# Cross attentions ranked without a gap, and the context's projections for layers two and three begun during the first top-k scores

## The chip, the cores and the metric

The kernel runs on the eight cores of one Trainium2 chip. Each core has its own engines: TensorE (PE; PEld is its loading of weights), VectorE (DVE), ScalarE (ACT), GpSimd (POOL) and SyncE (SP, which issues the DMAs here). A batch of 16 samples is split two to a core, and the cores exchange nothing. The metric is the device time of the slowest core in microseconds.

## The reference

Four blocks are applied in sequence to `x` (16 samples, 256 tokens, 128 channels, 16 heads of 8). The context has 1601 tokens per sample. Cut to what matters:

```python
x = L0(x, cond, ctx)                        # mixture of experts over an evidence attention
# L1: windowed self attention, top-k cross attention, SwiGLU
x = x + g1 * self_attn(ln(x))               # windows of 64 tokens, rolled by 32
q = ln(x) @ w_q;  k, v = ctx @ w_kv         # 16 heads
scores = q @ k.T / sqrt(8)                  # 256 x 1601 per head
top_s, top_i = top_k(scores, 16);  o = softmax(top_s) @ v[top_i]
x = x + g2 * (o @ w_co);  x = x + g3 * swiglu(ln(x))
# L2: self attention, plain cross attention over ctx, GELU feed-forward
# L3: plain cross attention over ada_ln(ctx)
```

So each sample has three cross attentions over 1601 context tokens: one with top-k, two plain ones.

## The kernel before

Six phases run one after the other; the last, `net`, holds everything from layer one's self attention on, for both samples (b = 0 and 1), and is the one that the change touches.

**Lanes and steps.** A lane is a line of attentions. Lane `x` has six instances in the order a = 0 to 5: top-k for b 0 and 1, the first plain cross attention for b 0 and 1, the second for b 0 and 1. Each instance has four steps g of four heads, so the steps of the lane are x0 to x23 (n = 4a + g). Lane `s` has the four self attentions.

**One step of lane x.** A `fill` is PE writing scores into PSUM (L1041). In a top-k step there are eight tiles of 128 x 1601 scores; one tile takes four PSUM banks, and there is room for one tile at a time. DVE reads it twice (`red`: MAX8 at L1297, MATCH_REPLACE8 at L1301) and takes a second MAX8 of the rest from SBUF (`second`, L1317). In a plain step there are 26 fills, each with a maximum by DVE (`red`, L1311). Then `known` makes each row's shift, `split` on POOL cuts it into three bf16 parts (L980 to L986), `shiftT` turns them on PE (L1049), `shiftC` copies them on ACT (L1188), and `shiftD` is a DMA that puts them into the rows of the queries. Only then come 26 `st` pieces (PE computes the scores anew, transposed and shifted, L1060). ACT takes the exponential of each (`exp`, L1209); in a top-k step ACT first compares (`below`, L1196) and PE masks (`mask`, L1068). PE weighs the values after every four pieces (`pv`, L1085), into one bank.

**Buffers.** The keys of a step have one buffer per g, so `kload` for step n waits for the last `st` of step n - 4. The values have a single buffer: `vload` of an instance (L883, L885) waits for the last `pv` of the instance before.

**The side items.** The keys and values of the context for the two plain cross attentions are made in 28 items j, seven for each layer and sample, of 256 context tokens each: `sidein` (SP loads), `side` (PE, L1167 and L1170), `sidea` (ACT copies, L1269 to L1271), `sidel` (POOL), `sidem` (ACT, L1278), `sidelo` (POOL) and `sidekeep` (SP stores, L938 and L941). There are two sets of buffers: `sidea` of item j waits until the stores of item j - 2 have landed.

**What sets the order.** `plan` lists every piece as a task with an engine, a duration, the tasks it follows with a lag, and a rank. `arrange` plays the tasks through once, before the kernel is built: at each turn it takes the engine whose next task can start soonest, and of that engine's tasks that could start within 0.1 us of it the one of the lowest rank. The result is one fixed order per engine. On the chip each engine works through its list in order, and a piece that has to wait holds up everything behind it on that engine. Ranks in lane x are `base + g` with small offsets: fills rank from `base + g - 1.45`, `st` and `exp` from `base + g`. Self attentions and the small work of a sample (norms, projections, feed-forward) have ranks from -1000, so they go first. The plan books 2.2 us from a side store's issue to its landing, 6.0 us for a load of the values.

## Time and profile before

| what | value |
|---|---|
| median of three runs | 1164.04 us (1159.78 to 1164.05) |
| profiled execution, its own time | 1159.9 us |
| its span, slowest core (core 6) | 1158.0 us |
| spans of the eight cores | 1144.3 to 1158.0 us |
| PE busy | 938.6 us (81%) |
| DVE busy | 757.5 us (65%) |
| ACT busy | 659.6 us (57%) |
| side items, first and last DMA issued | 202.2 and 372.7 us |
| top-k tiles on DVE, first and last start | 289.1 and 709.9 us |

The span runs from the first to the last instruction of one core. Busy shares are means over stages with different limits, so they are read stage by stage in what follows. The clock of PE is shown as the share that was granted: 1.00 is 2.4 GHz, 0.50 is 1.2 GHz.

### The profile page before, as it was taken

The numbers are of one execution on the slowest core, as the hardware profiler recorded it, in microseconds if no ns is written. First come the engines' busy times: TensorE is split into PE (matmuls) and PEld (weight loads), VectorE is DVE, ScalarE is ACT, GpSimd is POOL, SyncE is SP. The second block draws the span as 40 slices with busy tenths as digits, with TensorE's granted clock in tenths as the row PEclk, the third lists the DMA queues.
The fourth block names the chain that finished last, engine by engine and source line by source line (L and its number), as shares of the span: only waits on it lengthen the run. The fifth ranks groups of instructions, "written<-read, shape, count | busy, mean of one in ns | idle before, by whom it ended". The sixth has DMA issues, their size and how long they took to land.

```text
span 1158.0 us, 17670 instructions; the slowest of 8 cores (1144.3 to 1158.0 us)
## 1 busy us (share of the span) xinstructions
PE 938.6 (81%) x6385; PEld 507.5 (44%) x6414; DVE 757.5 (65%) x1234; ACT 659.6 (57%) x1252; POOL 118.5 (10%) x341
## 2 busy tenths in 40 slices
PE   5664987468556877777878887998999999999997
PEld 4442865346333332323433332454555455455453
DVE  0353501233788899999778998656666876786870
ACT  0332221244325685765455787885794786787686
POOL 0110001333434000000000000001100000000000
PEclk9956986656755796877666899798897997999898
DMA  3598700653432011102020211034133233214000
GB/s 100 140 174 222 151 18 1 170 133 94 96 102 73 1 38 38 24 15 70 0 81 1 59 38 39 2 71 112 25 80 70 59 71 77 54 43 102 12 2 6
DMA packets 75096, 77.10 MB, mean 67 GB/s; under 512 B 10139, under 2 KB 66651, under 8 KB 72883
## 3 DMA queue, kind: packets, MB, share of 16 engines
q1 hardware_dynamic: 75010, 75.97, 28.0%
q8 instruction: 52, 0.85, 0.3%
q14 instruction: 34, 0.28, 0.1%
HBM read 51.97 MB, written 23.78 MB: 65 GB/s over the span
## 4 chain that ended last, share of the span: by engine, by line
PE 42%; DVE 18%; DMA 7%; ACT 6%; issue 5%; SPq 3%; POOL 1%; another core or an unknown queue 0%; DVEq 0%; ACTq 0%; POOLq 0%
PE net_psum L1041 11%; PE net_psum L1085 11%; PE net_psum L1060 11%; DVE net_rest L1301 6%; DVE net_top_a L1297 5%; DVE net_top_b L1317 4%; ACT net_probs L1209 4%; DMA k_cross<-net_side_parts 3%; PE net_psum L1068 1%; DVE net_partial L1311 1%; PE net_psum L1167 1%; DMA qs_cross<-net_shift_rows_x 1%; PE net_psum L1158 1%; PE net_psum L1144 1%; PE net_psum L1114 1%
## 5 line engine op out<-in xcount | busy, mean ns | idle before, releaser
L1209 ACT ACTIVATE net_probs<-net_psum,net_exp_bias_plain 128x512 f32<-128x512 f32 (+1 forms) x464 | 283.0, 687 | 63.3 <-PE net_psum L1060 61.3
L1311 DVE TENSOR_REDUCE net_partial<-net_psum 128x1 f32<-128x512 f32 (+1 forms) x416 | 253.6, 664 | 70.9 <-PE net_psum L1041 70.0
L1041 PE MATMUL net_psum<-ks_cross,qs_cross 75*128 75x512 bf16 (+1 forms) x768 | 220.1, 376 | 29.8 <-DVE net_rest L1301 24.8
L1060 PE MATMUL net_psum<-qs_cross,ks_cross 75*128 75x256 bf16 (+1 forms) x1248 | 222.0, 290 | 21.9 <-ACT net_probs L1209 13.7
L1085 PE MATMUL net_psum<-net_probs,net_values_x 128*32 128x256 f32 (+1 forms) x2496 | 186.9, 418 | 14.6 <-ACT net_probs L1209 12.9
L1060 PEld LDWEIGHTS net_psum<-qs_cross,ks_cross 75*128 75x128 bf16 (+1 forms) x1248 | 112.7, 103 | 129.0 <-ACT net_probs L1209 64.7
L1209 ACT ACTIVATE net_probs<-net_psum,net_exp_bias_topk 128x512 f32<-128x512 f32 (+1 forms) x208 | 133.8, 685 | 59.7 <-PE net_psum L1068 42.6
L1196 ACT ACTIVATE net_below<-net_psum 128x512 bf16<-128x512 f32 (+1 forms) x208 | 115.6, 596 | 35.6 <-PE net_psum L1060 35.5
L1297 DVE MAX8 net_top_a<-net_psum 128x8 f32<-128x1601 f32 x64 | 116.7, 1824 | 25.7 <-PE net_psum L1041 25.5
L1041 PEld LDWEIGHTS net_psum<-ks_cross,qs_cross 75*128 75x128 bf16 x768 | 68.5, 105 | 118.7 <-DVE net_partial L1311 34.0
L1317 DVE MAX8 net_top_b<-net_rest 128x8 f32<-128x1601 f32 x64 | 116.9, 1826 | 1.7
L1301 DVE MATCH_REPLACE8 net_rest<-net_top_a,net_psum 128x1601 f32<-128x1601 f32 x64 | 116.3, 1817 | 0.0
L1085 PEld LDWEIGHTS net_psum<-net_probs,net_values_x 128*32 128x32 f32 (+1 forms) x2496 | 69.1, 116 | 94.6 <-ACT net_probs L1209 47.5
L1068 PE MATMUL net_psum<-net_below,neg_ident_bf_sb 128*128 128x512 bf16 (+1 forms) x179 | 75.6, 448 | 11.2 <-ACT net_below L1196 7.6
L1167 PE MATMUL net_psum<-net_side_in,w_ctx_sb 128*128 128x256 f32 (+1 forms) x56 | 27.1, 582 | 44.3 <-ACT net_side_rows L1271 28.7
L1269 ACT ACTIVATE net_side_parts<-net_psum,cols_sb 128x256 bf16<-128x256 f32 (+1 forms) x28 | 12.7, 454 | 81.3 <-DMA k_cross<-net_side_parts 64.5
L980 POOL CAST net_shift_parts_x<-net_stat_x 128x8 bf16<-128x8 f32 x24 | 4.5, 189 | 485.4 <-DVE net_stat_x L1336 261.2
L1311 DVE TENSOR_REDUCE net_stat_s<-net_psum 128x2 f32<-128x512 f32 (+1 forms) x48 | 30.4, 686 | 26.4 <-PE net_psum L1041 25.1
L1068 PEld LDWEIGHTS net_psum<-net_below,neg_ident_bf_sb 128*128 128x128 bf16 (+1 forms) x208 | 19.7, 104 | 58.0 <-ACT net_below L1196 41.6
L1041 PE MATMUL net_psum<-ks_self,qs_self 79*128 79x128 bf16 (+1 forms) x128 | 24.7, 361 | 13.1 <-issue 4.4
L1167 PEld LDWEIGHTS net_psum<-net_side_in,w_ctx_sb 128*128 128x128 f32 x56 | 13.0, 288 | 50.1 <-issue 45.9
L1060 PE MATMUL net_psum<-qs_self,ks_self 79*128 79x128 bf16 (+1 forms) x128 | 24.6, 348 | 4.4 <-DMA qs_self<-net_shift_rows_s 3.7
(255 smaller groups left out, 960.7 us busy)
## 6 DMA issues: line engine op xcount, KB each, us to landing
ks_cross<-k_cross SPq DMA_DIRECT2D x72, 300.2 KB
net_values_x<-v_cross SPq DMA_DIRECT2D x6, 864.0 KB
k_cross<-net_side_parts SPq DMA_DIRECT2D x24, 192.0 KB
qs_cross<-q_parts SPq DMA_DIRECT2D x24, 150.0 KB, 7.0
v_cross<-net_side_rows SPq DMA_DIRECT2D x24, 144.0 KB
q_parts<-w_mod_sb SPq DMA_DIRECT2D x15, 192.0 KB, 2.2
q_parts<-w_first_sb SPq DMA_DIRECT2D x15, 192.0 KB, 2.3
qs_self<-q_parts SPq DMA_DIRECT2D x16, 150.0 KB, 3.2
```

What stands on the lines that cost most here:

```text
L1041: last = pe.matmul(out[:, at:at + c1 - c0], qs[l][g][0:rows_q, h, qt * 128:qt * 128 + 128], ks[l][g][0:rows_q, h, c0:c1], start=True, stop ...
L1060: last = pe.matmul(bank("st", l, n, u)[0:p, i * width:(i + 1) * width], ks[l][g][0:rows_q, h, c * 128:c * 128 + p], qs[l][g][0:rows_q, h, ...
L1068: pe.matmul(bank("st", l, n, u)[0:p, :], neg_ident[:, 0:p], below[:, nth("below", l, n, u) % 3, :], start=False, stop=True, skip_group_che ...
L1085: last = pe.matmul(out[32 * h:32 * h + 32, q0:q0 + width], values[l][0:p, head:head + 32], probs[0:p, at, h * width:(h + 1) * width], star ...
L1167: pe.matmul(out[:, 0:n], w["ctx"][:, 2 * layer, :], side_in[j % SIDE][:, 0:n], start=True, stop=True)
L1196: act.activation(below[0:p, at % 3, :], bank("st", l, n, u)[0:p, :], ACT.Relu, scale=-1e20).then_inc(below_ready, 1)
L1209: act.activation(probs[0:p, slot["probs", l, n, c][0], q0:q0 + BANK], bank("st", l, n, u)[0:p, :], ACT.Exp, bias=exp_bias["topk" if kind = ...
L1269: act.activation(side_parts[i][:, 0, 0:n], bank("side", j)[:, 0:n], ACT.Identity, bias=bias)
L1297: dve.max(top_a[:, n % 2, i, :], s_ps).then_inc(first_ready, 1)
L1301: dve.match_replace(rest[:, at % 2, :], top_a[:, n % 2, i, :], s_ps, -3e38).then_inc(s_free[l], 1)
L1311: dve.tensor_reduce(out, psum[:, first_bank, 0:k * width].rearrange("p (k n) -> p k n", k=k), AX.X, ALU.max, negate=True).then_inc(s_free[ ...
L1317: dve.max(top_b[:, n % 2, i, :], rest[:, at % 2, :]).then_inc(seconds_ready, 1)
```

## The change

The change edits `plan` alone; no instruction is added or removed. The base rank of an instance in lane x becomes `QUADS * a` (0, 4, 8, ...) in place of `10 * a`, so the ranks of one instance's last step and of the next instance's first step now meet. All side items get rank 8 in place of 500 + j, and the plan lets the load of item j begin only after fill j + 4 of the top-k tiles. That dependency exists in the plan alone: the kernel itself waits for no fill there. A few durations of the plan are shortened, which can alter the order too.

```diff
-        base = -1000 + 10 * (0 if layer == 0 else 3) + b + 5 if l == "s" else 10 * a
+        base = -1000 + 10 * (0 if layer == 0 else 3) + b + 5 if l == "s" else QUADS * a
...
-                    add("PE", ("fill", l, n, i), 0.23 if kind == "cross" else 0.5, after, rank,
+                    add("PE", ("fill", l, n, i), 0.22 if kind == "cross" else 0.5, after, rank,
...
-                add("ACT", ("exp", l, n, u), 0.66, ready_at, rank, ("probs", ("probs", l, n, c)) if first else None, [("st", l, n, u)])
+                add("ACT", ("exp", l, n, u), 0.56, ready_at, rank, ("probs", ("probs", l, n, c)) if first else None, [("st", l, n, u)])
...
     for j, (layer, b, r, n) in enumerate(SIDE_ITEMS):
-        rank, part = 500 + j, n / T
-        add("SP", ("sidein", j), 0.06, [(("side", j - SIDE), 0.2)] if j >= SIDE else [], rank)
+        rank = B * QUADS
+        begun = ("fill", "x", *divmod(j + 4, HQ * QT))
+        add("SP", ("sidein", j), 0.06, [(begun, 0)] + ([(("side", j - SIDE), 0.2)] if j >= SIDE else []), rank)
```

The order of instructions shows it at three places. The lines of the changed kernel in `net` are one higher.

The first place is PE at the start of `net`, up to the scores of layer one's self attention (`ks_self`, `qs_self`); rows with `net_side_in` are side items. Before:

```order
L1167 MATMUL net_psum<-net_side_in,w_ctx_sb 128x256
L1170 MATMUL net_psum<-w_ctx_sb,net_side_in 128x128 x2
L1121 MATMUL net_psum<-ident_f_sb,w_mod_sb 128x128 x2
L1121 MATMUL net_psum<-ident_f_sb,w_first_sb 128x128 x2
L1167 MATMUL net_psum<-net_side_in,w_ctx_sb 128x256
L1170 MATMUL net_psum<-w_ctx_sb,net_side_in 128x128 x2
L1128 MATMUL net_psum<-w_mod_sb,w_rest_sb 128x256 x2
L1136 MATMUL net_psum<-w_rest_sb,w_mod_sb 128x128 x2
```

Of the side items 0 to 10 stand ahead of the first top-k fill there, and all the others by the middle of the second step's fills. The same place on PE in the changed kernel:

```order
L1122 MATMUL net_psum<-ident_f_sb,w_mod_sb 128x128 x2
L1122 MATMUL net_psum<-ident_f_sb,w_first_sb 128x128 x2
L1129 MATMUL net_psum<-w_mod_sb,w_rest_sb 128x256 x2
L1137 MATMUL net_psum<-w_rest_sb,w_mod_sb 128x128 x2
L1129 MATMUL net_psum<-w_first_sb,w_rest_sb 128x256 x2
L1137 MATMUL net_psum<-w_rest_sb,w_first_sb 128x128 x2
L1042 MATMUL net_psum<-ks_self,qs_self 128x128 x28
```

No side item is left ahead of the top-k fills; the first one now stands behind the fifth fill of x0.

The second place is PE where step x1 ends and x2 begins: the first fill of x3 (`ks_cross` on 128x512), the turn of x2's shift (`net_shift_parts_x`) and x2's first `st` and `mask` pieces. Before:

```order
L1041 MATMUL net_psum<-ks_cross,qs_cross 128x512 x3
L1041 MATMUL net_psum<-ks_cross,qs_cross 128x65
L1085 MATMUL net_psum<-net_probs,net_values_x 32x256 x4
L1096 MATMUL net_psum<-ident_f_sb,net_o_t_x 128x128 x2
L1049 MATMUL net_psum<-ident_bf_sb,net_shift_parts_x 24x128
L1041 MATMUL net_psum<-ks_cross,qs_cross 128x512 x3
L1041 MATMUL net_psum<-ks_cross,qs_cross 128x65
L1060 MATMUL net_psum<-qs_cross,ks_cross 128x256 x6
```

The same place on PE in the changed kernel, from the first fill of x3 on:

```order
L1042 MATMUL net_psum<-ks_cross,qs_cross 128x512 x3
L1042 MATMUL net_psum<-ks_cross,qs_cross 128x65
L1097 MATMUL net_psum<-ident_f_sb,net_o_t_x 128x128 x2
L1168 MATMUL net_psum<-net_side_in,w_ctx_sb 128x256
L1171 MATMUL net_psum<-w_ctx_sb,net_side_in 128x128 x2
L1168 MATMUL net_psum<-net_side_in,w_ctx_sb 128x65
L1171 MATMUL net_psum<-w_ctx_sb,net_side_in 65x128
L1050 MATMUL net_psum<-ident_bf_sb,net_shift_parts_x 24x128
L1168 MATMUL net_psum<-net_side_in,w_ctx_sb 128x256
L1171 MATMUL net_psum<-w_ctx_sb,net_side_in 128x128 x2
L1042 MATMUL net_psum<-ks_cross,qs_cross 128x512 x3
L1042 MATMUL net_psum<-ks_cross,qs_cross 128x65
```

Two side items more stand just above these rows, so a bunch of five (10 to 14) surrounds the turn of the shift; items 5 to 9, 15 to 19 and 20 to 23 stand in the same way around the turns of x1, x3 and x4; 24 and 25 stand around the turn of x7, and 26 and 27 ahead of x8's pieces. Items 0 to 4 follow one by one behind the fills of x0 and the first of x1. On ACT, at the same place in the changed kernel, the copies of two side items stand between the copy of the shift (`net_shift_rows_x`) and the first comparison of x2 (`net_below`), where before these two followed each other:

```order
L1189 ACTIVATE net_shift_rows_x<-net_psum 24x128
L1270 ACTIVATE net_side_parts<-net_psum,cols_sb 128x256
L1271 ACTIVATE net_side_value<-net_psum,cols_sb 128x256
L1272 ACTIVATE net_side_rows<-net_psum 128x32x8
L1270 ACTIVATE net_side_parts<-net_psum,cols_sb 128x65
L1271 ACTIVATE net_side_value<-net_psum,cols_sb 128x65
L1272 ACTIVATE net_side_rows<-net_psum 65x16x8
L1197 ACTIVATE net_below<-net_psum 128x512 x2
```

These copies are of items 12 and 13, and they wait for the stores of items 10 and 11. On SP the loads of items 12 to 15 now follow at once upon `kload` and `qload` of step x5.

The third place is PE where the instance a = 2 ends and a = 3 begins. Before, the rows from the last fills of x12 to its first `st` (the rest of a = 2, its `st` and `pv`, is all above them):

```order
L1041 MATMUL net_psum<-ks_cross,qs_cross 128x65 x4
L1041 MATMUL net_psum<-ks_cross,qs_cross 128x512
L1113 MATMUL net_psum<-w_rest_sb,net_o_norm_t_x 128x128
L1114 MATMUL net_psum<-rows_sb,ones_row 128x128
L1113 MATMUL net_psum<-w_rest_sb,net_o_norm_t_x 128x128
L1114 MATMUL net_psum<-rows_sb,ones_row 128x128
L1041 MATMUL net_psum<-ks_cross,qs_cross 128x512 x3
L1049 MATMUL net_psum<-ident_bf_sb,net_shift_parts_x 24x128
L1041 MATMUL net_psum<-ks_cross,qs_cross 128x512 x2
L1060 MATMUL net_psum<-qs_cross,ks_cross 128x256 x4
```

Between the last `st` of a = 2 and the first of a = 3 there are 16 fills and no `st`. The same place on PE in the changed kernel, from the last `st` of x11 (65 rows) and its last `pv` on:

```order
L1061 MATMUL net_psum<-qs_cross,ks_cross 65x256 x2
L1042 MATMUL net_psum<-ks_cross,qs_cross 128x512
L1086 MATMUL net_psum<-net_probs,net_values_x 32x256 x12
L1061 MATMUL net_psum<-qs_cross,ks_cross 128x256 x2
L1042 MATMUL net_psum<-ks_cross,qs_cross 128x512
L1061 MATMUL net_psum<-qs_cross,ks_cross 128x256 x2
L1042 MATMUL net_psum<-ks_cross,qs_cross 128x512
L1097 MATMUL net_psum<-ident_f_sb,net_o_t_x 128x128 x2
```

The fills of x12 and the turn of its shift now stand among the pieces of x11, and x12's first `st` follows right behind x11's last `pv`; x12's own first `pv` comes eight `st` later. The starts of a = 4 and a = 5 read alike.

## Rows read from the trace of the kernel before

**Rows 1.** The page's first part: span, busy time and share of PE.

```profile
span 1158.0 us, 17670 instructions; the slowest of 8 cores (1144.3 to 1158.0 us)
PE 938.6 (81%) x6385; PEld 507.5 (44%) x6414; DVE 757.5 (65%) x1234; ACT 659.6 (57%) x1252; POOL 118.5 (10%) x341
```

**Rows 2.** Busy time by stretch: length, engines in the header's order, clock, DMA.

```profile
core 6: us, PE busy (x) PEld busy (x) DVE busy (x) ACT busy (x) POOL busy (x), PEclk, DMA share, GB/s
289.00:347.00 58.00, 33.28 (x116) 22.35 (x115) 45.60 (x42) 17.67 (x51) 24.13 (x49) 0.65 0.43 98
347.00:399.00 52.00, 39.71 (x172) 15.74 (x176) 44.71 (x36) 30.70 (x65) 12.15 (x27) 0.60 0.15 43
399.00:541.00 142.00, 109.72 (x704) 42.44 (x712) 134.44 (x118) 97.17 (x175) 2.53 (x13) 0.82 0.15 32
760.00:880.00 120.00, 112.09 (x969) 62.53 (x969) 75.85 (x166) 83.74 (x152) 10.79 (x41) 0.90 0.32 79
870.00:884.00 14.00, 11.92 (x66) 5.26 (x64) 11.71 (x27) 2.41 (x6) 1.66 (x6) 0.70 0.63 144
```

**Rows 3.** Line L1297: ns min/median/max of one, first and last start.

```profile
L1297 DVE MAX8 net_top_a<-net_psum x64: 1800/1824/1835, 289.1 to 709.9; 128x8 f32<-128x1601 f32 x64
```

**Rows 4.** Timeline, sample 0: first norm (DVE), store of top-k queries (SP).

```profile
199.39 0.49 DVE L1379 BATCH_NORM_STATS2 net_stats<-X 128x6 f32<-128x128 f32 x2 [1.05 <-PEq L53]
278.70 1.48 SPq L920 DMA_DIRECT2D q_parts<-w_mod_sb  x3
```

**Rows 5.** Timeline, sample 1 in layer two: the same two events.

```profile
786.18 0.49 DVE L1379 BATCH_NORM_STATS2 net_stats<-X 128x6 f32<-128x128 f32 x2
840.97 1.50 SPq L920 DMA_DIRECT2D q_parts<-w_first_sb  x3
```

**Rows 6.** Instructions on `side_parts`: idle time before them by releaser (us, times).

```profile
  DMA k_cross<-net_side_parts: 64.5, 14
```

**Rows 7.** Busy time on `side_parts` (ACT, POOL), then on `side_in` (PE, PEld).

```profile
289.00:372.00 83.00, 15.14 (x36) 21.55 (x36) 0.60 0.38 92
...
199.00:372.00 173.00, 44.60 (x160) 35.66 (x160) 0.60 0.45 110
```

**Rows 8.** The chain: side stores, start and length; the first and last of six.

```profile
295.45 4.99 DMA k_cross<-net_side_parts
...
346.52 4.08 DMA k_cross<-net_side_parts
```

**Rows 9.** Timeline at x2: split of the shift (POOL), first comparison (ACT) and its idle time.

```profile
446.15 0.19 POOL L980 CAST net_shift_parts_x<-net_stat_x 128x8 bf16<-128x8 f32 x1 [45.84 <-DVE net_stat_x L1333]
...
452.04 1.08 ACT L1196 ACTIVATE net_below<-net_psum 128x512 bf16<-128x512 f32 x2 [4.30 <-PE net_psum L1060]
```

**Rows 10.** DMA issues: count, KB each, median us to landing.

```profile
qs_cross<-q_parts SPq DMA_DIRECT2D x24, 150.0 KB, 7.0
...
net_side_in<-ctx_turned SPq DMA_DIRECT2D x12, 128.0 KB, 2.6
```

**Rows 11.** Timeline at the end of a = 2: exponentials (ACT), load of values (SP).

```profile
865.59 6.08 ACT L1209 ACTIVATE net_probs<-net_psum,net_exp_bias_plain 128x512 f32<-128x512 f32 x10
...
872.83 0.39 SPq L883 DMA_DIRECT2D net_values_x<-v_cross  x1
...
883.90 1.27 ACT L1209 ACTIVATE net_probs<-net_psum,net_exp_bias_plain 128x512 f32<-128x512 f32 x2 [2.65 <-PE net_psum L1060]
```

**Rows 12.** The same stretch in three parts, columns as in group 2.

```profile
871.00:876.00 5.00, 4.17 (x41) 1.61 (x33) 4.80 (x11) 1.05 (x3) 0.00 (x0) 0.97 0.95 202
876.00:881.00 5.00, 4.81 (x13) 2.47 (x13) 3.39 (x11) 0.02 (x1) 1.07 (x6) 0.50 0.82 198
881.00:890.00 9.00, 7.95 (x28) 4.94 (x32) 4.41 (x9) 5.26 (x9) 0.59 (x1) 0.53 0.01 2
```

**Rows 13.** A wait of PE in layer two's self attention, and what followed it.

```profile
801.00:805.00 4.00, 0.78 (x16) 0.21 (x8) 0.96 (x3) 1.19 (x3) 0.00 (x0) 0.88 0.53 154
805.00:821.00 16.00, 15.80 (x83) 8.81 (x83) 10.37 (x19) 6.56 (x15) 3.84 (x20) 0.50 0.15 49
```

10 lines of the change are left out of this document (5 added, 5 removed).

## The prediction, made before the changed kernel ran

> **What bounds the kernel now.** I read the page's busy shares first. PE is busy for 81% of the span [rows 1], which says little, since the limit moves from stage to stage. So I cut `net` into stretches [rows 2]. From 399 to 541 us (steps x2, x3 and x4, 24 top-k tiles) DVE is busy for 134.4 of 142 us, or 5.6 us a tile: three passes of 1.8 us [rows 3] and little else. There DVE sets the pace, and 7.6 us of idleness remain, 2.5 a step. From 289 to 399 us (x0 and x1) the same work goes on, but DVE idles for 12.4 and 7.3 us. This is where the side items run: ACT waited 64.5 us, in 14 waits, for their stores to land [rows 6], and the chain of waits goes through those stores one after another [rows 8]. After 716 us PE is the bound: 112.1 of 120 us from 760 to 880. The exception is the start of each new plain cross attention, where from 870 to 884 us PE falls to 11.9 of 14 at a clock of 0.70 and ACT does almost nothing.
>
> All sums are against the profiled execution's own 1159.9 us; the median of the three runs is 4.1 us higher.
>
> **Term 1, the start: -24.5 us.** Sample 0 goes from its first norm at 199.39 to the store of its top-k queries at 278.70 [rows 4]: 79.3 us, with eleven side items ahead of the first top-k fill on PE and their waits on ACT, POOL and SP. Layer two has the same chain for sample 1 without side items: 786.18 to 840.97 [rows 5], 54.8 us, beside the cross attentions of sample 0. The difference is 24.5 us. The two are not equal (windows against whole rows, the other sample against a cross attention), so I allow 15 to 30. The first top-k tile should start near 265 us in place of 289.1 [rows 3]. Nothing else can begin the top-k earlier, and DVE is the bound behind it, so this shifts all that follows.
>
> **Term 2, steps x0 and x1: -14.7 us.** DVE's 12.4 and 7.3 us of idleness fall to the 2.5 a step of x2 to x4. In the new order x0 has items 0 to 4 one by one behind its fills, while ACT has no exponentials to do; I price that at nothing, its cover being the 5.6 us that DVE spends on each tile. If the cover fails, it costs what such items cost before, which is in the next term.
>
> **Term 3, the bunches: +22 us.** Items 5 to 23 come in four bunches around the turns of x1 to x4. No row of before shows such a bunch, so I take it from two sides.
>
> - *From below:* before, 18 items ran from 289 to 372 us (36 instructions on ACT, two of each item [rows 7]) and cost DVE the 14.7 us above, 0.82 each. Nineteen items make 15.6 us.
> - *From above:* the new order, read in sequence. SP issues a bunch's loads right behind `kload` and `qload` of step n + 4. A query load there lands after 7.0 us, an undisturbed side load after 2.6 [rows 10], so PE stands 4.4 us too long at that side item, with `shiftT`, the next fill and every `st` behind it. On ACT, two side copies stand ahead of the first comparison, and they wait for stores of the same bunch: one turn of the two buffers, 10.2 us (six stores from 295.45 to 346.52, five turns [rows 8]). The making of the shift covers 5.9 us of this anyway (446.15 to 452.04, of which ACT idled 4.3 at the end [rows 9]); 4.3 us stay. Together 8.7 a bunch, less the 2.5 us of slack that a step has: 6.2, or 25 for the four.
>
> A second turn in each bunch stands later among the exponentials, where it may or may not be caught up; for it I add 3 to the upper figure, which makes 28. The middle of 15.6 and 28 is 22. The ends for the range: 0 (all of it inside waits that are there already) and 82 (two whole turns for each of four bunches).
>
> **Term 4, items 24 to 27: +6.4 us.** They fall into the stretch that PE bounds. One item is 1.6 us of PE (44.6 us for 28 [rows 7]); before, that time lay in a stretch where PE waited. If PE has gaps there, as in 7.9 of the 120 us from 760 to 880, it is 0.
>
> **Term 5, three starts of a plain cross attention (a = 3, 4, 5): -9 us.** At each, ACT's exponentials pause from 871.67 to 883.90 [rows 11], since fills alone keep PE waiting for DVE. PE loses 2.1 us idle from 870 to 884 [rows 2], and its clock is at 0.50 and 0.53 from 876 to 890 [rows 12], so 2.5 and 4.2 us of its 14 are lost (half speed is 1.2 GHz). Together that is 8.8 us. With the fills spread among the pieces of the step before, this goes. But the next wait is ready: the values have one buffer. Their load is issued at 872.83 when the last `pv` is done [rows 11]; the DMA engines are 0.95 and 0.82 busy until 881 and at 0.01 after [rows 12], so it lands some 8.2 us after its issue. In the new order eight `st` pieces stand between that `pv` and the next, at ACT's pace of 0.61 us (ten in 6.08 [rows 11]) 4.9 us. PE then stands for 3.3 us, and the rest of its queue with it. Such a wait can cost the clock too: from 801 to 805 PE worked 0.8 of 4 us, and from 805 to 821 it ran at 0.50 [rows 13], which is 8 us. So a start gains 8.8 - 3.3 = 5.5 if the clock holds and loses 2.5 if it falls as long; I take 3, with a third of that clock loss. Three starts give -9, between -26 (no wait at all) and +7.
>
> The shortened durations matter only through the order, and are in these terms.
>
> The Trainium skill, "DMA: Bandwidth & Descriptors", section "Anatomy of one DMA — SWDGE (gpsimd) path", gives a transfer 2.0 us plus its bytes at 436 GB/s. By that the 864 KB of values would land after an estimated 4.0 us, ahead of the eight pieces, and a side store of 192 KB after 2.5; term 5 would be -26 and term 3 near 8. The rows here say 8.2 us for the values and 4.1 to 5.0 for a side store, so I do not go by it.
>
> **Sum.** -24.5 - 14.7 + 22 + 6.4 - 9 = -19.8, so 1140.1 us against the own time of 1159.9. The median of runs may lie a little higher as it does now; I say **1141 us**.
>
> **Rivals.**
>
> - *Transfers land as the plan books them* (2.2 and 6.0 us). For it: the plan leaves just that room. Against it: 4.1 to 5.0 and 8.2 in the rows, and 64.5 us of such waits. Bunches then cost 2 us each (items 5 to 23 as cheap as the slack of a step leaves them), and the starts gain 8.8 each: -24.5 - 14.7 + 8 + 6.4 - 26 = -50.8, so 1109 us. The page's rule above would lead here. Chance 0.16.
> - *The bunches eat what the start gives.* At 8.7 us a bunch with no slack taken off (35) and starts that gain nothing because the wait for the values replaces them: -24.5 - 14.7 + 35 + 6.4 = +2.2, so 1162 us, no change. For it: both waits are in the order in black and white. Against it: DVE idled little per item before. Chance 0.17.
> - *Slower: the two-deep buffers of the side items.* If a bunch lets both its turns of 10.2 us through to DVE, less 4.3 of ACT's idleness, 16 us each: -24.5 - 14.7 + 64 + 6.4 = +31, so 1191 us. Place: ACT's second pair of copies and PE's fills behind the masks of the same step. It decides against the kernel from (24.5 + 14.7 + 9 - 6.4) / 4 = 10.5 us a bunch. For it: fills do stand behind masks that wait for those copies. Against it: 18 items in a row cost only 14.7 us before. Chance 0.09.
> - *The forecast*, with 1123 to 1157 as its own range: chance 0.58.
>
> **How the numbers follow.** About 0.5% (5.8 us round the median of 1164.04) is what a measurement can tell here from no change: 1158.2 to 1169.9 us. Faster: 0.56 of the forecast and the first rival's 0.16, so 0.72. Same: 0.02 of the forecast and 0.14 of the second rival, so 0.16. Slower: 0.09 and 0.03 of the second, so 0.12. The range from 1103 to 1163 leaves out the slower rival, the upper part of the second and the lower tail of the first, some 0.18 together. The sum of all best ends (-30 - 14.7 + 0 + 0 - 26, 1089 us) and of all worst ones (-15 - 14.7 + 82 + 6.4 + 7, 1226 us) lie outside, since the terms would all have to err one way.
>
> **What would show it.** First MAX8 near 265 us (term 1). DVE idle for some 3 us in x0 (term 2). From x1 to x4 DVE idle for 6 to 9 us a step in place of 2.5, in waits for fills right behind `shiftT`, with ACT waiting on `k_cross<-net_side_parts` (term 3). The last top-k tile 10 to 25 us earlier than 709.9. At the starts of a = 3, 4 and 5 a pause of the exponentials of 3 to 5 us in place of 12, ended by the load of `net_values_x` (term 5). The forecast is wrong if x1 to x4 keep 2.5 us of idleness (then the first rival), or lose more than 10 each (then the third).

## The result and the profile after

The changed kernel takes 1186.85 us (median of four runs, 1183.57 to 1188.68) where the kernel before took 1162.47 in the same comparison: a ratio of 1.0181 [1.0137, 1.0226]. It is slower by 24 us, where the forecast was 23 us faster. The page's first part (lines of `net` are one higher from here on):

```profile
span 1186.9 us, 17699 instructions; the slowest of 8 cores (1170.2 to 1186.9 us)
PE 950.6 (80%) x6414; PEld 507.1 (43%) x6414; DVE 758.6 (64%) x1234; ACT 660.7 (56%) x1252; POOL 118.9 (10%) x341
```

DVE and ACT are busy for 1.1 us more than before [rows 1]. PE has the same matmuls (29 are missing from the record of before) and is busy for 12.0 us more. So the 24 us are waits and PE's clock, not work. To see where they lie I took the same events from both traces (the first MAX8 or maximum of a step, DVE's last addition of an instance) on all eight cores, and the median over the cores. The last column spreads the prediction's terms over these stretches as well as that can be done: the last of term 3's four bunches stands in part in x5, so up to a quarter of the 22 belongs one row lower.

| stretch | before, us | after, us | change | forecast |
|---|---|---|---|---|
| up to the first top-k tile | 286.7 | 266.2 | -20.5 | -24.5 (term 1) |
| steps x0 and x1 | 106.7 | 97.5 | -9.2 | -14.7 (term 2) |
| x2 to x4 | 142.2 | 157.9 | +15.7 | +22 (term 3, four bunches) |
| x5 to x7 | 174.5 | 190.1 | +15.5 | 0 |
| x8 to the end of a = 1 | 51.3 | 60.0 | +8.7 | +6.4 (term 4) |
| from there to the end of a = 2 | 112.2 | 125.8 | +13.7 | 0 |
| a = 3 to 5 | 275.2 | 276.7 | +1.6 | -9 (term 5) |

All of it together is +26.0 (medians don't add exactly). The first top-k tile, the row that answers to [rows 3] (this core started 3 us later than the median one):

```profile
L1298 DVE MAX8 net_top_a<-net_psum x64: 1814/1832/1835, 269.5 to 713.6; 128x8 f32<-128x1601 f32 x64
```

The tiles start 20 us earlier and the last of them comes at 713.6, 4 us later than before. In between, by stretch (length, busy time of each engine, granted clock, DMA); first the kernel before in x5, x6 and x7, which the rows ahead of the prediction left out:

```profile
541.00:616.00 75.00, 59.06 (x263) 28.79 (x271) 61.64 (x82) 32.98 (x59) 6.41 (x23) 0.61 0.15 42
616.00:670.00 54.00, 45.89 (x298) 19.38 (x294) 48.19 (x56) 36.94 (x69) 2.66 (x9) 0.81 0.12 32
670.00:716.00 46.00, 37.27 (x267) 14.93 (x271) 44.73 (x41) 37.14 (x69) 0.78 (x4) 0.93 0.12 27
```

And the changed kernel, which answers to [rows 2] as well:

```profile
core 5: us, PE busy (x) PEld busy (x) DVE busy (x) ACT busy (x) POOL busy (x), PEclk, DMA share, GB/s
270.00:316.00 46.00, 21.89 (x62) 11.82 (x63) 45.00 (x41) 7.52 (x19) 9.06 (x18) 0.50 0.21 55
316.00:366.00 50.00, 39.87 (x233) 15.62 (x232) 44.92 (x39) 33.56 (x66) 5.56 (x15) 0.80 0.17 40
366.00:527.50 161.50, 125.80 (x734) 53.83 (x734) 135.11 (x112) 108.76 (x217) 29.43 (x66) 0.78 0.27 57
527.50:606.00 78.50, 61.34 (x279) 31.03 (x278) 59.52 (x80) 36.13 (x70) 13.00 (x35) 0.67 0.26 67
606.00:671.00 65.00, 59.10 (x304) 23.65 (x304) 51.70 (x61) 38.65 (x71) 3.10 (x11) 0.61 0.11 27
```

Read down DVE: in x0 it idles 1.0 us (46.00 less 45.00), so five side items, one behind each fill, cost nothing there. In x2 to x4 (366 to 527.5) the same 135 us of work take 161.5. In x6 (606 to 671) PE is busy for 59.1 of 65 us at a clock of 0.61, where before it was 45.9 of 54 at 0.81: the same work at a lower mean clock. (Over the eight cores x6 took 53.5 to 65.1 us, before 50.7 to 55.8; this core is among the worst.) What DVE and ACT wait for in x2 to x4, from the groups of instructions and the table of waits:

```profile
L1298 DVE MAX8 net_top_a<-net_psum 128x8 f32<-128x1601 f32 x24 | 43.8, 1825 | 22.6 <-PE net_psum L1042 22.6
ACT net_side_parts L1270 <- DMA k_cross<-net_side_parts: 19.7, 7, 5.2
ACT net_side_parts L1270 <- DMA k_cross<-net_side_parts: 33.3, 10, 7.4
```

DVE waits 22.6 us for fills, and ACT 19.7 us, in seven waits, for the stores of side items, as the prediction read it out of the order. In the whole kernel (last row) these are 33.3 us, half of what they were [rows 6], but now they stand among exponentials. What becomes of the earlier tiles is seen where ACT copies the weighted values of a step (`net_o_t_x`), which closes the step's exponentials. Medians over the cores, in us:

| event | before | after | change |
|---|---|---|---|
| copy of x0 | 401.6 | 361.5 | -40.1 |
| copy of x1 | 439.0 | 413.7 | -25.4 |
| copy of x2 | 484.7 | 464.3 | -20.5 |
| copy of x3 | 531.0 | 521.4 | -9.6 |
| end of a = 0 (its addition on DVE) | 538.8 | 538.3 | -0.5 |
| copy of x4 | 637.7 | 637.3 | -0.4 |

Behind DVE's tiles, the exponentials lose 30 us from x0 to x3, and at the end of a = 0 the gain is gone. Sample 0's network and self attention, which go first, can begin only there. The copy of x4 on the two profiled cores (timeline), before and after:

```profile
646.17 0.38 ACT L1221 ACTIVATE net_o_t_x<-net_psum 128x256 f32<-128x256 f32 x1
```

```profile
646.99 0.38 ACT L1222 ACTIVATE net_o_t_x<-net_psum 128x256 f32<-128x256 f32 x1 [0.72 <-PE net_psum L1086]
```

The tiles of x4 began at 473.5 in place of 494.0, but ACT is through with the step at the same time. It is not short of time there: it is busy for 33.0 of 75 us in x5 before, and for 36.1 of 78.5 after. Nor does DVE set the pace in x5: it works for 61.6 of the 75 us and for 59.5 of the 78.5. DVE was still 12.1 us ahead when x5 began, 0.5 when x7 began, and 3.7 behind when x8 began. Behind 720 us, PE waits as follows (first up to the end of a = 2, then from 890 to 1150):

```profile
PE net_psum L1042 <- ACT net_side_rows L1272: 7.4, 2, 6.8
PE net_psum L1042 <- issue: 3.0, 3, 2.2
PE net_psum L1042 <- DMA ks_self<-k_self: 3.0, 1, 3.0
```

```profile
PE net_psum L1086 <- DMA net_values_x<-v_cross: 10.4, 3, 3.8
```

The 6.8 us are a fill that waits for a bank that a late side item holds, whose copy waited 7.39 us for a store. The last row is the three starts of a plain cross attention: 10.4 us, or 3.5 each (3.3 to 3.8), where the prediction had 3.3.

### The profile page after: what moved, and what is told of

Read it like the earlier page. It is cut to its first block, busy times and chain, and to the rows that moved or that the text cites. A ratio compares the mean times of both kernels' runs of the same rounds, so it can differ in the third digit from the quotient of the medians.

```text
span 1186.9 us, 17699 instructions; the slowest of 8 cores (1170.2 to 1186.9 us)
## 1 busy us (share of the span) xinstructions
PE 950.6 (80%) x6414; PEld 507.1 (43%) x6414; DVE 758.6 (64%) x1234; ACT 660.7 (56%) x1252; POOL 118.9 (10%) x341
## 4 chain that ended last, share of the span: by engine, by line
PE 45%; ACT 10%; DVE 10%; DMA 9%; issue 6%; SPq 2%; POOL 1%; ACTq 0%; DVEq 0%; POOLq 0%
PE net_psum L1086 16%; PE net_psum L1061 10%; PE net_psum L1042 9%; ACT net_probs L1210 6%; PE net_psum L1069 3%; ACT net_below L1197 3%; DVE net_partial L1312 3%; DMA k_cross<-net_side_parts 2%; DMA net_values_x<-v_cross 2%; DVE net_rest L1302 2%; DVE net_top_a L1298 2%; DVE net_top_b L1318 1%; DVE net_stat_s L1312 1%; PE net_psum L1159 1%; DMA net_side_in<-ctx_normed 1%
## 5 line engine op out<-in xcount | busy, mean ns | idle before, releaser
L1061 PE MATMUL net_psum<-qs_cross,ks_cross 75*128 75x256 bf16 (+1 forms) x1248 | 246.5, 296 | 34.0 <-ACT net_probs L1210 18.4
L1042 PE MATMUL net_psum<-ks_cross,qs_cross 75*128 75x512 bf16 (+1 forms) x768 | 233.5, 376 | 49.7 <-DVE net_rest L1302 31.1
L1086 PE MATMUL net_psum<-net_probs,net_values_x 128*32 128x256 f32 (+1 forms) x2496 | 193.6, 432 | 22.3 <-ACT net_probs L1210 10.6
L1042 PEld LDWEIGHTS net_psum<-ks_cross,qs_cross 75*128 75x128 bf16 x768 | 72.5, 106 | 123.2 <-issue 41.1
L1069 PE MATMUL net_psum<-net_below,neg_ident_bf_sb 128*128 128x512 bf16 (+1 forms) x208 | 90.4, 463 | 9.5 <-ACT net_below L1197 5.2
L1069 PEld LDWEIGHTS net_psum<-net_below,neg_ident_bf_sb 128*128 128x128 bf16 (+1 forms) x208 | 20.5, 105 | 66.3 <-ACT net_below L1197 54.6
L1042 PE MATMUL net_psum<-ks_self,qs_self 79*128 79x128 bf16 (+1 forms) x128 | 21.6, 315 | 21.7 <-DMA qs_self<-q_parts 14.6
L1006 POOL TENSOR_TENSOR net_side_value<-net_side_value,net_side_parts 128x256 f32<-128x256 f32 (+1 forms) x28 | 17.3, 617 | 199.6 <-ACT net_side_rows L1272 199.6
L1168 PE MATMUL net_psum<-net_side_in,w_ctx_sb 128*128 128x256 f32 (+1 forms) x56 | 22.5, 491 | 14.1 <-DMA net_side_in<-ctx_normed 9.7
```

The source lines that it names most:

```text
L1006: pool.tensor_tensor(side_value[i][:, 0:n], side_value[i][:, 0:n], side_parts[i][:, 0, 0:n], ALU.subtract).then_inc(side_left, 1)
L1042: last = pe.matmul(out[:, at:at + c1 - c0], qs[l][g][0:rows_q, h, qt * 128:qt * 128 + 128], ks[l][g][0:rows_q, h, c0:c1], start=True, stop ...
L1061: last = pe.matmul(bank("st", l, n, u)[0:p, i * width:(i + 1) * width], ks[l][g][0:rows_q, h, c * 128:c * 128 + p], qs[l][g][0:rows_q, h, ...
L1069: pe.matmul(bank("st", l, n, u)[0:p, :], neg_ident[:, 0:p], below[:, nth("below", l, n, u) % 3, :], start=False, stop=True, skip_group_che ...
L1086: last = pe.matmul(out[32 * h:32 * h + 32, q0:q0 + width], values[l][0:p, head:head + 32], probs[0:p, at, h * width:(h + 1) * width], star ...
L1168: pe.matmul(out[:, 0:n], w["ctx"][:, 2 * layer, :], side_in[j % SIDE][:, 0:n], start=True, stop=True)
```

## The experiments

The table has the ratio to the kernel before, measured on the same chip, with its 95% interval, and what each stretch of the table above changed against the kernel before (core medians of one profiled execution; the cores of a kernel differ by 2 to 12 us in most such stretches, so single changes under 4 us are not read). The end of a = 2 is no clean border with ranks without a gap, as fills of a = 3 then stand ahead of it; there the last two columns are best read together. "Sides" is the side items' new rank and plan dependency, "ranks" is `QUADS * a`, "times" the shortened durations.

| kernel | ratio | start | x0, x1 | x2-x4 | x5-x7 | to end a=1 | a=2 | a=3-5 |
|---|---|---|---|---|---|---|---|---|
| the change | 1.0181 [1.0137, 1.0226] | -20.5 | -9.2 | +15.7 | +15.5 | +8.7 | +13.7 | +1.6 |
| sides | 0.9994 [0.9968, 1.0020] | -18.8 | -14.7 | +22.7 | +3.8 | +11.2 | -5.9 | -1.3 |
| ranks | 1.0035 [1.0009, 1.0060] | -0.3 | +0.6 | -1.5 | +1.4 | +1.1 | +3.6 | -0.3 |
| times | 1.0342 [1.0288, 1.0395] | +4.9 | +6.0 | +27.2 | -6.8 | -4.1 | +6.8 | +5.3 |
| ranks and times | 1.0446 [1.0408, 1.0483] | +6.0 | +4.4 | +30.4 | +1.6 | -4.4 | +7.2 | +2.7 |
| times of ACT | 1.0383 [1.0236, 1.0531] | +3.0 | +1.4 | +11.9 | +6.1 | -1.9 | +2.0 | +24.3 |
| times of PE | 1.0085 [1.0042, 1.0127] | -2.2 | -1.1 | -1.0 | +4.1 | +0.1 | -0.9 | +5.8 |
| times of DVE | 1.0020 [0.9986, 1.0054] | +2.5 | -1.2 | -0.6 | -0.8 | +2.8 | +0.6 | -1.1 |
| the change, ACT's times as before | 1.0154 [0.9985, 1.0323] | -18.3 | -14.2 | +14.7 | +9.6 | +6.0 | +16.7 | +1.9 |
| sides and ranks | 1.0089 [1.0036, 1.0142] | -18.3 | -14.5 | +10.9 | +11.4 | +7.8 | +16.5 | -3.5 |
| the change, ACT's times as before, spread | 1.0032 [0.9993, 1.0070] | -17.3 | -12.5 | +14.6 | +1.9 | +5.3 | +7.5 | +1.6 |
| the change, spread | 1.0112 [1.0023, 1.0201] | -19.5 | -10.9 | +15.9 | +10.4 | +2.6 | +9.9 | +3.0 |
| sides, spread | 0.9887 [0.9821, 0.9952] | -18.7 | -11.0 | +15.0 | +0.5 | +3.0 | +1.7 | -0.3 |
| that, norm later | 0.9931 [0.9907, 0.9954] | -19.3 | -10.7 | +12.2 | +8.4 | +4.8 | -1.3 | +1.7 |
| that, landings | 0.9956 [0.9920, 0.9992] | -19.0 | -12.2 | +15.6 | +5.4 | +5.5 | -4.1 | +5.5 |
| norm later, times of ACT | 1.0142 [1.0110, 1.0174] | -19.3 | -11.2 | +11.7 | +13.7 | -4.1 | +4.1 | +21.7 |
| ACT planned longer | 1.0117 [1.0088, 1.0145] | +0.9 | -2.8 | -0.9 | -1.0 | +2.0 | +11.6 | +2.8 |
| sides, every third fill | 0.9873 [0.9820, 0.9927] | -18.2 | -12.3 | +9.6 | +4.0 | +6.9 | -4.8 | 0.0 |
| sides, none in x1 to x4 | 1.0248 [1.0150, 1.0347] | -18.5 | -13.4 | -0.4 | +5.0 | +54.5 | -3.3 | -0.7 |

**One part at a time.** Each kernel is the kernel before with one or two of the change's three edits (in short):

```diff
+        rank = B * QUADS;  begun = ("fill", "x", *divmod(j + 4, HQ * QT))     (sides)
+        base = ... else QUADS * a                                            (ranks)
+        0.22, 0.56/0.35, 0.22, 0.54, 0.22, 0.56, 1.0/0.6                     (times)
```

> The kernel before with the side items' new rank and their dependency on the top-k fills, and nothing else. In the changed kernel the start gained 19.6 us and x0, x1 13.8 us, the steps x2 to x4 lost 19.5, x5 to x7 lost 17.6, the stretch to the end of a = 1 10.8, a = 2 13.0 and the rest 1.4 (each the difference of the same points in the two traces). Theory S, the side items are the whole loss, since they make gaps in PE, and its clock stays at half speed behind them: this kernel shows everything except the last two, 1160 - 19.6 - 13.8 + 19.5 + 17.6 + 10.8 = 1174 us. Theory R, the late losses come from the ranks without a gap and the shortened durations, which order all that follows: this kernel keeps the gain of the start and the loss of x2 to x4, and pays the 6.4 us of side items 24 to 27: 1160 - 33.4 + 19.5 + 6.4 = 1152 us.

> The kernel before with the cross attentions ranked without a gap (4 ranks for each in place of 10), and nothing else. Theory S: the ranks matter at the starts of a new cross attention only; V waits of 3.4 us replace the pauses of the exponentials, so about no change, 1160 to 1163 us. Theory R: part or all of the 41 us of late losses stand here, 1175 to 1200 us, with the stretch from 541 to 716 us longer by some 17 us.

> The kernel before with the shortened planned durations, and nothing else. Theory S: the order changes little, 1160 us within 5. Theory R: if the durations, and not the ranks, misplace the work behind x5, this kernel is slower by up to 41 us, 1170 to 1200.

> The changed kernel with the side items as before: ranks without a gap and shortened durations. It has none of the 19.6 and 13.8 us gained at the start and none of the 19.5 us lost in x2 to x4. Theory S: it stays at the time before, 1160 to 1165 us, and the side items alone make the difference to the changed kernel. Theory R: it keeps the late losses of 17.6, 13.0 and 1.4 us and a part of 10.8: 1192 to 1200 us.

Sides alone make no difference, ranks alone +0.35%, times alone +3.4%, ranks and times +4.5%. Both theories fail. S does since the times alone cost 40 us with no side item moved. R does since the times cost them in x2 to x4 (+27.2) and not behind x5, and since the change as a whole, with sides, is some 30 us faster than ranks and times alone. The parts don't add: each moves the order that the others work on. But sides alone tell what terms 1 to 4 were worth by themselves: -33.5 us up to x2, given back by the end of a = 1 (+37.7).

**Which durations.**

```diff
-  ("below", l, n, u), 0.63      ("exp", l, n, u), 0.66
+  ("below", l, n, u), 0.54      ("exp", l, n, u), 0.56                              (ACT)
+  fill 0.22, st 0.22, mask 0.22, pv 1.0/0.6                                         (PE)
+  ("red", l, n, i), 0.56 if whole or kind != "cross" else 0.35                      (DVE)
```

> The kernel before with ScalarE's two planned durations alone shortened (comparison 0.63 to 0.54, exponential 0.66 to 0.56). The trace of before shows 0.595 and 0.684 for them in the steps x2 to x4, together 1.28 beside the 1.29 planned before and 1.10 planned after. Theory A: with ACT planned 15% too fast, PE's order holds more comparisons and exponentials between two fills than ACT can do, the fills of the top-k tiles come late, and DVE waits for them (28.5 us in 24 tiles with all the durations shortened, 3.2 before). Then this kernel has most of the 40 us that all the durations cost: 1185 to 1200 us. Theory P: it is the shorter durations of PE, whose clock is below full in these steps; then this kernel stays within 5 us of before, 1157 to 1167.

> The kernel before with PE's planned durations alone shortened (fill 0.23 to 0.22, scores again 0.24 to 0.22, mask 0.24 to 0.22, values 1.15 to 1.0 and 0.65 to 0.6). Theory A: about no change, 1157 to 1170 us. Theory P: the 40 us are here, 1185 to 1205 us.

> The kernel before with DVE's planned duration of a maximum alone shortened (0.67 to 0.56, 0.4 to 0.35; 0.663 in the trace). It concerns the plain cross attentions, behind 716 us, alone. With all the durations shortened, a = 2 and the two after it were each 7 us longer than before (119.3 for 112.5, 102.4 for 95.3, 102.3 for 95.2). Theory A: PE's order follows ACT there too, so this kernel is within 5 us of before, 1157 to 1167. Rival: DVE's fills planned too close make those 7 us each, and this kernel takes 1170 to 1182 us.

The total is theory A's: ACT's two numbers alone cost 3.8%, PE's 0.85% (just over A's "about no change"), DVE's nothing that shows. The place is A's only in part. DVE's wait for fills in x2 to x4 is where A said, at half the 28.5 us that all the durations brought. First with ACT's times shortened, then with them longer than before (the next experiment but one), both from the groups of DVE there:

```profile
L1297 DVE MAX8 net_top_a<-net_psum 128x8 f32<-128x1601 f32 x24 | 43.9, 1829 | 13.7 <-PE net_psum L1041 13.7
```

```profile
L1297 DVE MAX8 net_top_a<-net_psum 128x8 f32<-128x1601 f32 x25 | 45.5, 1821 | 3.9 <-PE net_psum L1041 3.8
```

The order shows what differs. Between the fourth and fifth fill of x3 (tiles 3.3 and 3.4) PE's list reads, before and with ACT's times shortened:

```
before: fill3.3 pv2.1 mask2.8 st2.9 st2.10 st2.11 mask2.9 mask2.10 st2.12 fill3.4
short:  fill3.3 pv2.1 mask2.8 mask2.9 st2.10 st2.11 st2.12 mask2.10 mask2.11 st2.13 fill3.4
```

Four masks in place of three stand there, each behind a comparison. Four in a gap are common in both lists; what counts is how many masks a fill has ahead of it in all. Against before, the fills of x2 have two to four more ahead of them, and 3.4 to 3.7 one more; with ACT's times longer, the fills of x2 from the second on have one to three fewer. Four comparisons and exponentials take ACT 5.1 us at the 1.28 a pair that the trace has, of the 5.6 us that DVE spends on a tile, so there is little room to catch up. The banks of the next tile come free when DVE begins its last MAX8, and a fill that is not done within those 1.83 us is waited for. That the masks make these fills late is read from the two orders and the two rows, not tested by itself. The larger part (24.3 us) comes in a = 3 to 5, where the exponentials of the profiled core pause for 23.0, 26.6 and 17.2 us at the three starts, in place of 12.2, 11.6 and 11.5 before. With all the durations shortened that part is only 5.3 us, so that the totals of the two kernels agree is partly chance.

Then the changed kernel with ACT's times as before:

```diff
-  ("below", l, n, u), 0.54      ("exp", l, n, u), 0.56
+  ("below", l, n, u), 0.63      ("exp", l, n, u), 0.66
```

> The changed kernel with ScalarE's two planned durations as before (0.63 and 0.66), all else as changed. Theory A: the durations cost 40 us alone, so with ACT's restored the changed kernel loses at least half of the 28 to 40: 1150 to 1165 us. Theory P: no better than the changed kernel, 1180 to 1190 us.

The interval, [0.9985, 1.0323], leaves both theories open for the time. The stretches say more: against the change, 5.9 us are won in x5 to x7 and 3.0 lost in a = 2, and a = 3 to 5 are unmoved. With ranks without a gap ACT's numbers no longer cost anything there. What they cost in the kernel before doesn't carry over. Two long transfers stand in this kernel's chain of waits (start and length), the first ahead of the end of a = 1, the second in a = 2, where the same store takes 2.09 us of the chain in the kernel before:

```profile
750.28 9.55 DMA k_cross<-net_side_parts
801.43 8.33 DMA v_self<-w_first_sb
```

**ACT's times as a dose.** The kernel before with:

```diff
-  ("below", l, n, u), 0.63      ("exp", l, n, u), 0.66
+  ("below", l, n, u), 0.69      ("exp", l, n, u), 0.72
```

> The kernel before with ScalarE's planned durations lengthened (0.63 to 0.69, 0.66 to 0.72; 1.41 for the pair, where the trace has 1.28). Theory A: fewer comparisons stand between two fills than ACT can do, so the fills are on time, DVE waits no more than before, and the time is within 6 us of before, 1155 to 1168. Rival: any change of these numbers shuffles the order, and the kernel loses 15 us or more, since the order of before is a chance find: 1177 or more.

Measured +1.2%. In x2 to x4 nothing is lost (-0.9, DVE's row above), as A says; but a = 2 loses 11.6 us: A for the mechanism, the rival for the price. Its reason, that any change of these numbers loses a chance find, does not hold in general: of the twelve kernels on the old ranks only this one and the times lose more than 5 us in a = 2, and six gain there.

**Sides against ranks, and the spread.** With ranks without a gap, rank 8 is that of x8, and the last items slip behind the first twelve fills of x9: two in the change (26 and 27), six with ACT's times as before, nine with sides and ranks. "Spread" puts them at fixed places, and plans longer landings:

```diff
-        rank = B * QUADS
-        begun = ("fill", "x", *divmod(j + 4, HQ * QT))
+        rank = -500
+        begun = ("fill", "x", *divmod(j if j < 8 else 2 * j - 8, HQ * QT))
...
-        add("PE", ("side", j), 1.4, [(("sidein", j), 2.2)], rank, ("one", ("side", j)))
+        add("PE", ("side", j), 1.4, [(("sidein", j), 4.4)], rank, ("one", ("side", j)))
-        free = [(("sidekeep", j - SIDE), 2.2)] if j >= SIDE else []
+        free = [(("sidekeep", j - SIDE), 6.0)] if j >= SIDE else []
```

> The changed kernel with all planned durations as before: ranks without a gap and the side items' new rank. Side items alone took 1162 us, ranks alone 1165. In its order items 17 to 27 no longer stand in step x5 (where side items alone put them) but behind the fills of x9, nine of them at one place, since the rank 8 that they have is now that of the first plain cross attention. Theory G, that this meeting of the two edits costs: with ACT's durations restored the changed kernel lost 20 us between the ends of a = 1 and a = 2, where a copy of a side item waited 8.5 us for a store and a self attention waited 9.9 us for its load; so 1175 to 1190 us here. Rival, that the shortened durations of PE and DVE caused that: 1155 to 1167 us.

> The changed kernel with ScalarE's planned durations as before, and the side items spread: the first eight one for each fill of x0, the others one for every second fill of x1 to x5, at rank -500, with planned landings of 4.4 us for their loads and 6.0 for their stores in place of 2.2. Theory G with the bunches: the steps x2 to x4 lose under 5 us in place of 19.5, and nothing of the side items stands in x8 and x9 any more; from 1184 us, less 15 in x1 to x4 and 20 behind 768 us: 1145 to 1155. Rival, that the work of the side items on ACT and PE costs wherever it stands: 1170 to 1190 us.

> The same spread of the side items in the changed kernel with its shortened durations. Theory A: the 40 us that ACT's shortened durations cost when they were shortened alone show here again, beside the same kernel with ACT's durations as before: 25 to 45 us more than that one, 1175 to 1195 us. Rival, that the short durations do no harm once the side items are out of the way: within 5 us of that one.

> The kernel before, with the side items spread as above and nothing else: ranks and durations of before. Side items alone gained 41 us up to the start of x2 (399.2 to 358.3) and lost it again in x2 to x7, in four bunches. Theory B (bunches): spread, they lose a few us a step, and 25 to 30 of the 41 stay: 1130 to 1140 us. Rival, that another wait takes their place, as the middle of the kernel is bound by sample 0's chain or PE's clock: 1150 to 1165 us.

Sides and ranks cost +0.9%, less than G's least (1175 us would be +1.1%) but in the place that G names: a = 2 goes from -5.9 and +3.6 to +16.5. Spreading takes 9 us of that away (16.7 to 7.5), so late items among x9's fills are about half of it there; the rest stays as ranks and times have it without any (+7.2). All six kernels that join the new ranks with another edit lose 7 to 17 us in a = 2. With ACT's times short, the spread kernel is worse by 0.8% (the two intervals overlap), mostly in x5 to x7 (+8.5): neither 25 us nor under 5. And spread sides on the old ranks and durations are 1.1% faster than before, the first version to beat both kernels, but not by the 25 to 30 us of theory B, as x2 to x4 still lose 15.0.

**What is late next in x2 to x4.** Spread, DVE's longest waits there are no longer for fills (the changed kernel with ACT's times as before; the norm's reciprocal waits for PE's sum, behind ACT):

```profile
DVE net_inv_x L1346 <- PE net_psum L1097: 12.8, 3, 4.9
DVE net_top_a L1298 <- PE net_psum L1042: 4.4, 4, 1.6
```

So the norm was planned later, then the landings as well, then ACT's times shortened:

```diff
-  add("DVE", ("norm", l, n), 0.55, [(("sumT", l, n), 0.2)], ...
+  add("DVE", ("norm", l, n), 0.55, [(("sumT", l, n), 5.0 if kind == "topk" and g < 3 else 0.2)], ...
...
-  (("vload", l, a), 6.0 if l == "x" else 2.2)         return [(("store", b, t), 2.2)]
+  (("vload", l, a), 9.0 if l == "x" else 2.2)         return [(("store", b, t), 4.5)]
```

> The kernel before with the side items spread (1151 us), and the norm of the top-k steps (but the last of each cross attention) planned 5.0 us behind PE's sum in place of 0.2. Theory N: ACT, which has the copies of the side items among its exponentials, is late for the sum, and DVE, whose order has the reciprocal ahead of the next top-k tile, waits 3.7 to 4.9 us a step; planned later, this goes: x2 to x4 take 145 to 150 us in place of 159, and the time is 1138 to 1145. Rival: the fills are late as well, and the wait moves from the reciprocal to the next MAX8: 1148 to 1153 us.

> The same, with the landing of the values planned at 9.0 us in place of 6.0 and that of the stores of queries, keys and values at 4.5 in place of 2.2, near what the traces show (8.2 to 9 and 4 to 8.5). Theory V: PE's order then has other work ahead of the waits for the values and for the self attention of layer two (4.5 us in the kernel with the side items spread, and its clock at half speed for some 15 us behind that): 8 to 15 us less than without. Rival: these waits are bound by the chain itself, and other work is not there to be had: within 4 us.

> The first kernel of this call with ScalarE's planned durations shortened (0.63 to 0.54, 0.66 to 0.56). Theory A: with the old ranks the shortened durations cost what they cost alone, 10 us in x2 to x4, 11 in x5 to x7 and 18 behind a = 2: 25 to 45 us more than without. Rival: their cost alone came from the place of the side items at the start, and they cost under 10 us here.

The rival wins the first (at 1155 us, just above its range): the wait moves back to the fills.

```profile
DVE net_top_a L1298 <- PE net_psum L1042: 15.9, 9, 3.0
```

The landings bring nothing (0.9956 beside 0.9931), so theory V falls; that there is no other work to be had for PE there, as its rival has it, is not shown by this. And ACT's times cost 2.1% more on the old ranks with the items out of the way (24.5 us), 20 us of it in a = 3 to 5: at the lower end of A's 25 to 45, over the rival's 10. In x2 to x4, where A has its mechanism, they cost nothing here (11.7 beside 12.2).

**A price for each item, or for how close they stand.** Edits in the spread kernel on the old ranks:

```diff
-  divmod(j if j < 8 else 2 * j - 8, HQ * QT)
+  divmod(j if j < 8 else min(3 * j - 16, 63), HQ * QT)      (every third fill)
+  divmod(j if j < 8 else j + 32, HQ * QT)                   (none in x1 to x4)
```

> The kernel with spread side items (one for every second fill, 1151 us), with one for every third fill from x1 to x7. Price theory: 10 items in place of 12 to 13 stand in x2 to x4 at some 1.3 us each, and the others pay in x5 to x7: x2 to x4 take 155 us, the time stays within 5 of 1151. Density theory: with two or three items a step, ACT has the time for them between its comparisons and exponentials (40 of 53 us busy with four items): x2 to x4 take 145 to 149 us, and the time is 1138 to 1146.

> The same with no side item in x1 to x4: items 8 to 27 begin with x5, one for each fill. Price theory: x2 to x4 take 142 to 146 us as before, and what is saved there is paid in x5 to x7 at the same price, up to 20 us: 1145 to 1155. Density theory the same or worse, 1150 to 1165. Theory C (cover): in x5 the chain of sample 0 (its network, the self attention) leaves DVE idle for 13 of 75 us in the kernel before, and items there cost little: x5 to x7 lose under 8 us, 1133 to 1143.

The price fits better. Items copied by ACT in x2 to x4, counted in the trace, against what these steps lost: 14 in the change (15.7 us), 12 with sides spread (15.0), 10 with sides and ranks (10.9), 8 at every third fill (9.6), none (-0.4). Ten of the eleven kernels with eight items or more there lose 1.0 to 1.3 us an item; sides alone, in bunches, loses 2.1 (22.7 for 11). So spreading took 7.7 us off sides alone, and nothing off the two kernels with the new ranks (14.7 to 14.6, 15.7 to 15.9). At every third fill the steps took 151.8 us, between the two theories (155, 145 to 149), as 8 items stood there and not 10; its 0.9873 [0.9820, 0.9927] is the lowest ratio, and does not part from sides spread (0.9887). Theory C falls: put behind x4, twenty items lose only 5.0 us in x5 to x7, but 54.5 up to the end of a = 1. Its stretches there:

```profile
690.00:740.00 50.00, 45.92 (x335) 19.05 (x339) 29.11 (x51) 44.53 (x82) 0.78 (x4) 0.94 0.10 23
740.00:795.00 55.00, 47.16 (x346) 20.85 (x353) 21.74 (x47) 46.14 (x85) 2.46 (x10) 0.91 0.25 57
```

DVE works 29 and 22 us there, ACT 44.5 of 50 and 46.1 of 55: it does the exponentials of x5 to x7, which come late, as the copy of x4 comes 40 us later than before (core medians). DVE's idleness in x5 was no cover for the exponentials. Yet ACT was not full either: from 560 to 690 us it is busy for 58.5 of 130. In PE's order all twenty items stand ahead of or among x4's pieces.

## Why the prediction was wrong

**Term 1** held: -20.5 for -24.5, within its 15 to 30, and every kernel with the sides moved has it (-17.3 to -20.5). **Term 2** held in its mechanism (DVE idles 1.0 us in x0); -9.2 for -14.7, and -14.7 in sides alone (that the digit agrees is luck); the 5 us between go with ACT's shortened times (-14.2 in the changed kernel without them).

**The step that failed** is the last sentence of term 1: "DVE is the bound behind it, so this shifts all that follows." DVE is the bound of the tiles in x2 to x4, but not behind them: in x5, for which the prediction had no row, it idles for 13.4 of 75 us before and for 19.0 of 78.5 after. What follows the tiles hangs on the exponentials of x0 to x3. They lost the lead step by step (-40.1, -25.4, -20.5, -9.6), a = 0 ended 0.5 us earlier than before, and sample 0's network can begin only there. The lead of 12.1 us that DVE had left at x5 was gone by x8, and x5 to x7 cost +15.5 where the sum has nothing. Sides alone show the same without the other two edits: -33.5 us at x2, and a ratio of 0.9994. The end of a = 0 is not the whole of it: with sides spread it came no earlier either (+2.2), and DVE kept 12.5 us of its lead to x8.

**Nothing for a = 2** is the other gap in the sum: +13.7. The two stretches are 29 of the 46 us between forecast and result (24, where the last bunch is counted in x5). The runs show that it takes the new ranks together with another edit (7 to 17 us; ranks alone 3.6, sides alone -5.9), and that late side items are a part of it.

**"The shortened durations matter only through the order, and are in these terms"** failed as well. They were in no term. Alone, all of them cost 3.4% and ACT's two 3.8%, against a plan that had been right for ACT (1.29 us planned for the pair, 1.28 in the trace). In the change itself their price is smaller and not settled: against the change with ACT's old durations the times don't part ([1.0137, 1.0226] and [0.9985, 1.0323]), x5 to x7 gain 5.9; spread, 0.8% and 8.5 us.

**Term 3** was near in size (15.7 in x2 to x4 for 22 in x1 to x4), and its signs are in the trace: DVE idles 26.4 us there, 8.8 a step (forecast: 6 to 9), and ACT waits 19.7 us for stores. But those waits are not its price: in sides alone, in sides and ranks and in the spread kernels with items in x2 to x4 (their slowest cores) ACT waits for no store there, and these steps lose 9.6 to 22.7 us all the same. The lower of its two ways of counting, a price for each item, was nearer, at 1.0 to 1.3 in place of 0.82. What makes that price is not settled: the wait moves from fills to the norm and back.

**Term 4** came out near in number (+8.7 for +6.4), and that is luck: it priced PE's time, and 6.8 us of it are one wait at a bank, while sides alone loses 11.2 there, and sides spread 3.0, with no item in that stretch. **Term 5** had its wait right to 0.2 us (3.5 a start) by two errors that cancel: the values came 9.6 to 10.1 us after their issue in place of 8.2, and PE was through with the eight pieces 6.2 to 6.3 us after it in place of 4.9. Its gain was wrong: +1.6 for -9, and the exponentials still pause for 7.6, 7.0 and 7.2 us in place of the 3 to 5 forecast. The clock at the start of a = 3, and after it:

```profile
908.00:914.00 6.00, 2.64 (x28) 1.24 (x32) 0.59 (x2) 0.44 (x1) 0.88 (x2) 0.62 0.29 85
914.00:920.00 6.00, 5.78 (x51) 2.96 (x44) 3.93 (x8) 3.98 (x7) 0.00 (x0) 0.81 0.00 0
920.00:926.00 6.00, 4.47 (x24) 2.28 (x22) 3.97 (x8) 3.52 (x7) 0.78 (x4) 1.00 0.00 0
926.00:932.00 6.00, 5.70 (x23) 4.68 (x23) 1.02 (x3) 1.69 (x3) 0.00 (x0) 0.54 0.00 1
932.00:938.00 6.00, 6.00 (x43) 2.91 (x45) 2.58 (x9) 3.94 (x7) 0.89 (x2) 0.61 0.01 3
```

Before, the slow stretch lay from 876 to 890 [rows 12]. Now it comes twice, in the wait (908 to 914) and again from 926 on, behind the next idleness of PE. Counted as the prediction did, these five rows of one core lose 5.4 us idle and 8.5 us to the clock, 13.9 in place of the 8.8 of before. The term that was mis-sized most is the clock, for which the prediction took a third of 8 us. Ranks alone, which is term 5 without the rest, changed a = 2 by +3.6 and a = 3 to 5 by -0.3. By the Trainium skill's rule that the prediction set beside this (2.0 us plus the bytes at 436 GB/s, "DMA: Bandwidth & Descriptors", section "Anatomy of one DMA — SWDGE (gpsimd) path", which gives it for transfers that GpSimd issues), the values would have landed after an estimated 4.0 us, without any wait. The trace, where SyncE issues them and PE waits 3.3 to 3.8 us three times, doesn't agree.

**Of the rivals,** "the bunches eat what the start gives" has the result of sides alone (1162), but not by its mechanism, as ACT waits for no store there in x2 to x4; the slower rival is nearest to the result of the change (1191), with a mechanism (16 us for each of four bunches) that the 15.7 us of x2 to x4 rule out.

**Open:** why the new ranks and another edit together cost 7 to 17 us in a = 2 (the self attention of sample 1 waits for its load and PE's clock is then at half, but before as after); what of x5 to x7 is the lower clock and what brings it about; and what an item's price is made of. Deeper buffers for the side items were not tried; as the loss of x2 to x4 stands without any wait for their stores, little is to be expected of them there.

## What to carry to other kernels

When a stage is shortened by starting it earlier, look not only at the engine that bounds the stage, but at the chain behind it: the gain is worth what reaches the point where the next serial piece of work can begin. Work moved into the stage can cost that chain even where its own waits are gone; here it was 1.0 to 1.3 us an item in most kernels, spread or not. A list scheduler's durations are part of the kernel: two numbers that a trace had borne out, made 15% too short, cost 3.8%. Measure each edit of such a change by itself and two by two, as here three edits of -0.1%, +0.35% and +3.4% make +1.8%.
